# Layer norm scale factors made by ScalarE and VectorE instead of GpSimd's power, with a tile's eight scatters in one run

## The diff under test

GpSimd's power is taken out. In its place ScalarE, between the first exponential of a frame's attention and the norm of the rear tile, computes Ln of the variance and then Exp with a scale of -0.5 of that. VectorE refines this guess g by one Newton step, g * (1.5 - 0.5 * g * g * v), in three small instructions ahead of the shift. GpSimd's eight scatters of a tile follow each other directly.

```diff
@@ -504,14 +511,11 @@
         def _(pool):
             turns = pool_turns
             pool.memset(zeros[:, :], 0.0).then_inc(pool_ready, 1)
-            pool.memset(half[:, :], -0.5).then_inc(pool_ready, 1)
             pool.wait_ge(consts_made, 11)
             pool.memset(pad_row[:, 0:ROW - 1], 0.0).then_inc(pool_ready, 1)
-            pool.wait_ge(pool_ready, 3)
+            pool.wait_ge(pool_ready, 2)
 
             def frame(s):
-                t = s.pair
-
                 def send(u, first, last):
 
                     for k in range(first, last):
@@ -519,7 +523,6 @@
                                                 out_offset=bass.IndirectOffsetOnAxis(ap=slot[u.r][:, k:k + 1], axis=0),
                                                 in_=row[u.r][:, :], in_offset=None).then_inc(sent[u.r], 16)
 
-                sent_first = K if isinstance(t.q, int) and t.n >= NT else K // 2
                 if s.at(-4).within(NT):
                     u = s.at(-4)
                     pool.wait_ge(slots_made, u.n + 1)
@@ -527,21 +530,7 @@
                     pool.wait_ge(row_named, u.n + 1)
                     pool.wait_ge(row_normed, u.n + 1)
                     settle(pool, turns)
-                    send(u, 0, sent_first)
-                lo = 0 if t.at(-1).within(NT) else 1
-                hi = 2 if t.at(2).within(NT) else 1
-                if lo < hi:
-                    pool.wait_ge(var_made, t.n + 3)
-                    if due(t.n + 2):
-                        pool.wait_ge(shift_made, t.n + 2)
-                    if due(t.n - 1):
-                        pool.wait_ge(row_normed, t.n - 1)
-                    if due(at_most(t.n + 2, NT)):
-                        pool.wait_ge(q_normed, at_most(t.n + 2, NT))
-                    pool.tensor_tensor(rstd[:, lo:hi], var_eps[:, lo:hi], half[:, lo:hi],
-                                       ALU.pow).then_inc(rstd_made, 1)
-                if s.at(-4).within(NT):
-                    send(s.at(-4), sent_first, K)
+                    send(u, 0, K)
             run_frames(pool, frame, 4, -2, 4, 28, NT + 3)
 
 
@@ -612,6 +601,15 @@
 
                 if t.within(NT):
                     probabilities(0)
+                lo = 0 if rear.within(NT) else 1
+                hi = 2 if front.within(NT) else 1
+                if lo < hi:
+                    act.wait_ge(var_made, t.n + 3)
+                    if due(t.n + 2):
+                        act.wait_ge(rstd_made, t.n + 2)
+                    act.activation(ln_var[:, lo:hi], var_eps[:, lo:hi], ACT.Ln).then_inc(ln_made, 1)
+                    act.wait_ge(ln_made, t.n + 3)
+                    act.activation(guess[:, lo:hi], ln_var[:, lo:hi], ACT.Exp, scale=-0.5).then_inc(guess_made, 1)
                 if rear.within(NT):
                     k = s.at(-1)
                     act.wait_ge(shift_made, t.n + 3)
@@ -863,11 +861,22 @@
                 if t.within(NT):
                     unit_max(1)
                 if lo < hi:
-                    dve.wait_ge(rstd_made, t.n + 3)
+                    dve.wait_ge(guess_made, t.n + 3)
+                    dve.scalar_tensor_tensor(out=guess_sq[:, lo:hi], in0=guess[:, lo:hi], scalar=-0.5,
+                                             in1=guess[:, lo:hi], op0=ALU.mult, op1=ALU.mult
+                                             ).then_inc(guess_sq_made, 1)
+                    dve.wait_ge(guess_sq_made, t.n + 3)
+                    dve.tensor_tensor(residue[:, lo:hi], guess_sq[:, lo:hi], var_eps[:, lo:hi],
+                                      ALU.mult).then_inc(residue_made, 1)
                     if due(rear.n):
                         dve.wait_ge(row_normed, rear.n)
                     if due(at_most(t.n + 2, NT)):
                         dve.wait_ge(q_normed, at_most(t.n + 2, NT))
+                    dve.wait_ge(residue_made, t.n + 3)
+                    dve.scalar_tensor_tensor(out=rstd[:, lo:hi], in0=residue[:, lo:hi], scalar=1.5,
+                                             in1=guess[:, lo:hi], op0=ALU.add, op1=ALU.mult
+                                             ).then_inc(rstd_made, 1)
+                    dve.wait_ge(rstd_made, t.n + 3)
                     dve.scalar_tensor_tensor(out=shift[:, lo:hi], in0=mean_var[:, lo:hi, 0], scalar=-1.0,
                                              in1=rstd[:, lo:hi], op0=ALU.mult, op1=ALU.mult).then_inc(shift_made, 1)
                 if t.within(NT):
```

More of the change, by code:

```diff
@@ L210, in build @@
         var_eps = sb("var_eps", [P, 2])
-        half = sb("half", [P, 2])
+        ln_var = sb("ln_var", [P, 2])
+        guess = sb("guess", [P, 2])
+        guess_sq = sb("guess_sq", [P, 2])
+        residue = sb("residue", [P, 2])
         rstd = sb("rstd", [P, 2])
@@ L342, in build @@
         var_made = sem("var_made")
+        ln_made = sem("ln_made")
+        guess_made = sem("guess_made")
+        guess_sq_made = sem("guess_sq_made")
+        residue_made = sem("residue_made")
         rstd_made = sem("rstd_made")
@@ L456, in _ @@
             frame(Step(-1, 1, 2))
-            sp.wait_ge(pool_ready, 3)
+            sp.wait_ge(pool_ready, 2)
             for g in range(NGRP):
```

## The program it belongs to

```python
def _layernorm(x, axis=-1, eps=1e-05):
    m = jnp.mean(x, axis=axis, keepdims=True)
    v = jnp.var(x, axis=axis, keepdims=True)
    return (x - m) / jnp.sqrt(v + eps)
...
    x = x + _L0_xattn_ref(_layernorm(x, axis=-1), ctx_512, ctx_512)
    x = x + _L0_ffn_ref(_layernorm(x, axis=-1), L0_ffn_gate_w, L0_ffn_w_gate, L0_ffn_w_up, L0_ffn_w_down)
# in _L0_ffn_ref: softmax router, top 8 of 32 experts, and per expert
        g = jnp.einsum('ech,ehi->eci', xg, w_gate)
        u = jnp.einsum('ech,ehi->eci', xg, w_up)
        y = jnp.einsum('eci,eih->ech', jax.nn.silu(g) * u, w_down)
```

## Where the time went without the edit

| | us |
|---|---|
| median of 3 runs | 1014.68 |
| lowest, highest | 1010.93, 1015.38 |
| the profiled execution: its own time | 1020.26 |
| the profiled execution: span of the trace | 1018.4 |
| busy: PE, DVE, POOL, ACT | 767.9, 592.3, 606.3, 519.6 |
| first stage: last scatter starts | 460.12 |
| second stage: first transposes start | 490.42 |

### One profiled run, no edit

One profiled execution on the slowest core, in us unless ns is written; L12 is line 12 of the kernel. 1 busy time (PEld: TensorE's weight loads), 2 busy tenths in 40 slices (PEclk: granted clock), 3 DMA queues, 4 the chain that ended last, 5 costly groups with the idle time before them and its releaser, 6 DMA issues.

```text
span 1018.4 us, 25234 instructions
## 1 busy us (share of the span) xinstructions
PE 767.9 (75%) x6318; PEld 706.2 (69%) x6319; DVE 592.3 (58%) x2350; ACT 519.6 (51%) x1155; POOL 606.3 (60%) x618
## 2 busy tenths in 40 slices
PE   4998888788788887510799999999999999970000
PEld 4987877677778876410699999898989899960000
DVE  4677778887777778330344435444444444427996
ACT  5666666667776675100455555555555555540000
POOL 1016667677766677670266666666666666662553
PEclk9997689999987799555799999999999999985555
DMA  6636667766676686338566656666666665619996
GB/s 153 212 108 217 227 211 244 245 232 227 228 230 223 210 271 223 102 120 204 152 194 197 194 182 194 181 203 188 187 192 197 183 199 180 195 45 396 423 422 243
DMA packets 142202, 214.70 MB, mean 211 GB/s; under 512 B 48674, under 2 KB 105260, under 8 KB 138032
## 3 DMA queue, kind: packets, MB, share of 16 engines
q1 hardware_dynamic: 109488, 134.79, 42.7%
q0 software_dynamic: 26112, 72.53, 19.7%
q10 hardware_dynamic: 6528, 6.63, 2.2%
HBM read 98.61 MB, written 119.44 MB: 214 GB/s over the span
## 4 chain that ended last, share of the span: by engine, by line
PE 38%; DMA 7%; issue 4%; DVE 4%; POOL 3%; ACTq 1%; SPq 0%; ACT 0%; DVEq 0%; POOLq 0%
PE psum L1158 18%; PE psum L1168 11%; PE psum L1147 6%; DMA part<-parts 5%; PE psum L1176 3%; POOL table L518 2%; DVE part L1010 1%; DVE part L1006 1%; ACTq L673 1%; DMA table<-pad_row 1%; DVE total L1016 0%; DVE inner L987 0%; DMA rows<-table 0%; DMA table<-row,slot 0%; ACTq L136 0%
## 5 line engine op out<-in xcount | busy, mean ns | idle before, releaser
L556 POOL DMA_INDIRECT parts<-y,targets x288 | 284.1, 986 | 170.3 <-issue 107.3
L518 POOL DMA_INDIRECT table<-row,slot x256 | 252.2, 985 | 88.9 <-issue 85.6
L1158 PE MATMUL psum<-w_gu,x_t 128*128 x1152 | 212.2, 327 | 0.0
L987 DVE SCALAR_TENSOR_TENSOR inner<-gated,weight,psum 128x96 f32<-128x96 f32 x288 | 77.6, 311 | 189.2 <-ACT gated L687 189.1
L1158 PEld LDWEIGHTS psum<-w_gu,x_t 128*128 128x128 f32 x1152 | 184.4, 191 | 0.5 <-issue 0.2
L1168 PE MATMUL psum<-w_dn,h_t 96*128 x576 | 148.8, 380 | 1.9 <-ACT h_t L700 1.9
L695 ACT COPY y<-psum 128x512 f32<-128x512 f32 x144 | 84.5, 587 | 84.0 <-PE psum L1168 83.5
L1147 PE MATMUL psum<-con,rows 128*128 128x128 f32 x576 | 88.0, 276 | 50.0 <-DMA rows<-table 46.7
L681 ACT COPY x_t<-psum 128x512 f32<-128x512 f32 x144 | 85.2, 591 | 61.7 <-PE psum L1147 61.1
L1168 PEld LDWEIGHTS psum<-w_dn,h_t 96*128 96x128 f32 x576 | 105.4, 190 | 10.3 <-issue 2.4
L1147 PEld LDWEIGHTS psum<-con,rows 128*128 128x128 f32 x576 | 66.7, 141 | 53.5 <-issue 51.9
(11 more groups left out here) (107 smaller groups left out, 1090.7 us busy)
## 6 DMA issues: line engine op xcount, KB each, us to landing
rows<-table SPq DMA_DIRECT2D x288, 148.5 KB
parts<-zeros SPq DMA_DIRECT2D x32, 1024.0 KB, 5.7
part<-parts SPq DMA_DIRECT2D x32, 1024.0 KB, 13.7
parts<-y,targets POOLq DMA_INDIRECT x288, 2.5
x_q<-x SPq DMA_DIRECT2D x32, 128.0 KB
x_r<-x SPq DMA_DIRECT2D x32, 128.0 KB
table<-row,slot POOLq DMA_INDIRECT x256
out<-done ACTq DMA_DIRECT2D x8, 512.0 KB, 14.4
```

Source lines behind the costliest of these rows:

```text
L518: pool.indirect_dma_start(out=table[:, :], out_offset=bass.IndirectOffsetOnAxis(ap=slot[u.r][:, k:k + 1], axis=0), in_=row[u.r][:, :], in_ ...
L556: pool.indirect_dma_start(out=parts[:, :], out_offset=bass.IndirectOffsetOnAxis(ap=targets[s.r][:, i:i + 1], axis=0), in_=y[s.slot(4)][:, ...
L1158: last = pe.matmul(gu_p[s.slot(2)][:, 2 * I * i:2 * I * (i + 1)], x_t[s.slot(2)][:, i, c, :], w_gu[:, c, bass.ds(at * (2 * I), 2 * I)], st ...
```

## A guess before measuring

The prediction took a loop through the engines, with none full, to set the first stage's frame. It summed 1014.7 + 48 - 3 = 1059.7 us and said 1058, range 1029 to 1080 us.

## On the chip

The kernel now needs 10.2% more time.

The changed kernel took 1116.41 us (median of 4 runs, 1114.74 to 1117.97) against 1013.49 us for the kernel before (median of 4, one run more than above): ratio 1.1017, 95% interval 1.0985 to 1.1049. It is slower by about 103 us; forecast was 1058 us, 1029 to 1080. The profiled execution's span is 1114.9 us, before 1018.4 us.

What follows compares the result with a forecast made beforehand.

Steps and rivals of the forecast that it cites:

- two table loads would come in each frame: First stage, ScalarE: Ln's table lacks Exp, so every frame loads twice, 1.28 us a load; chance 0.85.
- The rival: First stage: one table serves both functions, a frame grows by 0.6 us only, 1030 us in all; chance 0.15.
- the first load would hide in ScalarE's wait: ScalarE, first stage: the first load begins as the exponential ends at 387.13 and ends at 388.41, behind the variance.
- the shift would start about 1.4 us later: VectorE, first stage: Ln, a second load, Exp and the Newton step move the shift from 389.40 to about 390.8.
- 1.4 us a frame, about 48 us over 34 frames: First stage: the shift's delay by loads and Newton step, taken as the growth of each frame.
- estimated at 0.6 us a frame: VectorE, ahead of the shift: three dependent Newton instructions at 0.2 us each with hand-over.
- about 3 us would come back at the stage's end: End of first stage: of VectorE's 5.33 us wait for the power behind eight scatters, about 3 us goes.

Runs made afterwards that it cites:

- two copies of 1.26 and 1.24 us: Changed kernel with one table loaded once, plus a ScalarE copy ahead of the wait for the variance and another between Ln and Exp: 1089.75 us, ratio 1.071.

## Review

### Why the prediction was wrong

The main cause of the loss is the change of function table, twice in every frame of the first stage. With both functions in one table that is loaded once, the kernel took 1043.1 us instead of 1116.4: the loads cost 73 of about 103 us. The other part is the Newton step: without it too, the kernel took 1010.8 us, 32 us less again and 0.7% less than the kernel before. Both costs are longer waits on a loop through all engines and, with them, a lower clock of TensorE: the frame of the first stage grew by 3.14 us, of which 1.74 us are the longer way through ScalarE and VectorE and about 1.4 us the clock. The forecast had only the first of these two.

- That two table loads would come in each frame was forecast with a chance of 0.85, and the trace shows 35 ahead of Ln and 35 ahead of Exp, of 1.28 us each. The rival was that one table serves both. It did not occur with the loads as they were placed automatically; with that table loaded once by hand the kernel took 13 us more than the 1030 us forecast for this case, and there too the clock was lower (0.74 against 0.85 before). The Trainium skill, page "ScalarE: Activation LUTs", section "Table sets: the hidden batching unit", names the set natural_log_exp_and_others for both functions and counts one load for ln and then exp. The trace of the changed kernel disagrees (two a frame), and the run with that set loaded by hand agrees.
- That the first load would hide in ScalarE's wait and that the shift would start about 1.4 us later held within 0.4 us: in the frame at 309 us the shift starts 3.8 us after the exponential, 1.5 us later than before, and the mean distance from the exponential to the norm of the rear tile (the path) grew by 1.74 us. In 12 of 35 frames the first load started only after the variance, 0.25 to 0.58 us late, which the forecast had not foreseen. With one table, a single load a frame, placed by hand ahead of the wait for the variance, began at once in all 35 frames and cost only 5 us in all (1048.2 against 1043.1 us).
- The step that failed is "1.4 us a frame, about 48 us over 34 frames". It took the longer path for the whole growth of the frame and put TensorE's clock at nothing, without a reason. The frame grew by 3.14 us, from 12.40 to 15.54, which is 94 us over 30 frames; another 8.6 us were lost ahead of them. The trace before had the sign: its clock falls in some slices, and from the third to the 29th frame, counted from the first norm of a rear tile, those with a granted clock of 0.86 or more took 11.3 to 12.3 us and the six with 0.55 to 0.75 took 12.8 to 14.6 us. In the changed kernel the first 29 frames took 14.2 to 16.2 us at 0.59 to 0.78.
- What the missing part is was shown by keeping TensorE busy. With 12 useless transposes a frame in its longest new wait, and both table loads left in, the granted clock in the first stage rose from 0.64 to 0.85 of full speed, as before the change, the frame fell from 15.54 to 14.14 us and the kernel from 1116.4 to 1074.2 us. Its frame was then 1.74 us longer than before the change, and its own path 1.90 us. The same transposes made the kernel before 40 us slower, so they are no gain of their own. About 1.4 of the 3.14 us are therefore the clock, 42 us in all; probably the clock took more, as the transposes may also cost time. The Trainium skill, page "TensorE: Matmul & The Clock Gate", section "Part 1: The HAM clock gate", says that the slow clock is the default and that activity of TensorE releases it. The run with transposes agrees, with 0.85 against 0.64.
- The Newton step was estimated at 0.6 us a frame. With one table it took 0.73 us from the start of its first instruction to the start of the shift, and the mean path was 0.60 us longer with it than without it. With its own loss of clock (0.84 to 0.74) it cost 1.17 us a frame (13.47 - 12.30).
- That about 3 us would come back at the stage's end, where VectorE had waited for the power behind eight scatters, was right: the last shift followed 2.6 us after the start of its variance instead of 5.6 us. The last norm followed 3.4 us sooner on the one before it, and 4.7 us sooner with one table (11.05 instead of 15.79 us).

What the eight scatters in one go do by themselves was not tried; together with Ln and Exp in one table, and without the Newton step, they cost nothing (1010.8 us). What makes the clock fall is not settled beyond this: it fell as the waits on the loop grew (0.84, 0.74, 0.69, 0.64 at paths of 2.44, 3.04, 3.75 and 4.28 us), and rose to 0.85 when the longest of TensorE's new waits was filled. The sum of TensorE's waits does not tell it: between 80 and 380 us it was 48 us in the kernel before, 44 us in the changed kernel and 39 us with one table.

### What to carry to other kernels

Before a function goes to ScalarE inside a loop, find out whether one table holds it and its neighbours, and load that table by hand ahead of the loop: that a common table exists did not keep the automatic loads away here. Otherwise count two loads for each trip to the function and back. A gap of ScalarE hides a load only if the result is not needed before the gap ends; here the first load of a frame fitted and the second did not.

Where TensorE's granted clock falls in some frames already, added path can cost about twice its length: here the frame grew by 1.07, 2.41 and 3.14 us for 0.50, 1.21 and 1.74 us of path. This is one kernel, and the factor need not be the same in another. In this kernel the clock line of the page and frames of two lengths could have told it beforehand.

### What the runs showed of the hardware

- A table load did not overlap with what stood beside it on ScalarE: the next instruction began 0.01 us after it ended (310.13 plus 1.28, Ln at 311.42), while beside a copy of 1.26 us Ln began about 0.1 us before it ended. With two loads the mean path was 0.53 us longer than with two copies of 1.26 and 1.24 us. About 0.4 us of that are the three overlaps and the lengths, and the rest is about what the late first loads come to (4.7 us of idle time over 31 frames, 0.15 us each).
- Whether a load ran ahead of the wait of the instruction that it served depended on the frame. In 12 of 35 frames it began only about 0.1 us after the variance that Ln waited for; in others it did not wait for it. At the end of the first stage it began at 519.40, and the variance came at 523.79. Where the load was placed by hand ahead of the wait, it began within 0.03 us of the end of the instruction before it in all 35 frames.

```profile
519.40 1.28 ACT L610 ACT_TABLE_LOAD   x1
...
523.79 0.15 DVE L851 TENSOR_SCALAR var_eps<-mean_var 128x1 f32<-128x1 f32 x1
...
523.98 0.20 ACT L610 ACTIVATE ln_var<-var_eps 128x1 f32<-128x1 f32 x1 [3.30 <-DVE var_eps L851]
```

- More work for TensorE, 12 transposes a frame, made the changed kernel faster by 42 us, where it filled a wait of 38.4 us in 300 us, and the kernel before slower by 40 us, where that wait was 6.4 us. In the kernel before, eight transposes took 1.09 us at 236.17 us, where the granted clock was 1.00 (2.4 GHz), and 1.95 us at 413.96 us, where it was 0.50 (1.2 GHz).
